# Attention layers in one pipeline: inverse transform, statistics from the row transform, roots on ScalarE

## Chip, cores, metric

One Trainium2 chip, eight NeuronCores, one launch of the same program on each. The time is the device time of the slowest core in microseconds. A core has TensorE (PE), VectorE (DVE), ScalarE (ACT), GpSimd (POOL) and the DMA queues that SyncE (SP) issues to. Each engine works through its own queue in order; they meet on semaphores.

## What is computed

An input of 2 x 32 images of 128 x 128 goes through four residual layers, each on a normalised x. The change touches layers 0 and 1, which have the same form (layer 0 adds biases and affine norms). Cut to what matters:

```
xn = inorm(xa)                              # xa = group-normalised x, one channel per image
k, q, v = three spectral layers of xn, 32 heads
av = softmax(q k^T / n) v                   # over the 32 images of a batch entry
p  = spectral_conv(av, P) + skip            # back to one channel
a  = inorm(p + xa, attn_w, attn_b)          # "attention"
an = inorm(a, norm2_w, norm2_b)
m  = gelu(inorm(spectral_conv(an, m0)) + s0*an)
m  = inorm(spectral_conv(m, m1)) + s1*m
x  = x + inorm(m, mon_w, mon_b) + a
```

`spectral_conv` is an rfft2, a product with complex weights on 64 x 33 modes, and an irfft2. `inorm` takes mean and variance over an image and divides by sqrt(var + 1e-5).

## The kernel before

Each core holds all 32 images of its batch entry, image rows on the 128 partitions, 128 columns an image. Images are worked on in groups of four (512 columns, one PSUM bank), NU = 8 groups. Two spectral convolutions follow each other, so a layer has NM = 16 group passes.

After the attention product (`rep`, L1004) the code of a layer has two parts.

First the inverse transform of p: for u in 0..8, TensorE makes zi (L1018, bank 4), ScalarE copies it (L764), TensorE makes p (L1027, bank 5), VectorE adds the skip into XA (L1325) and takes the image statistics (L395). The statistics of 16 images at a time go through a round: `pe_mean` (L322), `dve_var_in` (L339 to L342), `pe_var` (L328), a root on ScalarE (`act_std`, L333), reciprocal and factors on VectorE. `attention_factors` and `next_factors` do this for the attention norm and for norm2 behind it, with a second root (L772). `an` (L400, `scale_images`) then writes the normalised images to FF.

Then a pipeline of STEPS = NM + 10 = 26 steps, written out by hand on every engine. Group pass m is in step m for the first transform G (L1049, banks 0 and 4; ScalarE copies it with a negated extra half, L782 and L783), in step m + 1 for the second (L1062, L1063, two matmuls an image, banks 1 and 5), the product with the weights (L1413, L1414) and its sum on GpSimd (L663), in step m + 2 for zc (L1074, banks 2 and 6; copy L795), in step m + 3 for h (L1083, bank 3; copy L810), in step m + 4 for the statistics of h (L395). Every two passes have a "first" round for the norm inside the convolution; in step m + 7 VectorE scales h (L400) and adds the skip (L1395), and ScalarE does the gelu (L789). The second convolution's output has a "second" round; then ScalarE applies its factors (L803, `out_factors`, `out_ready`) and GpSimd adds into x (L670, `x_done`), which the next layer's group norm waits for. `plus_attention` (L1356) adds the attention part into x. `round_of` says which round is in which step.

The three `pe_mean` and `pe_var` kinds share bank 7.

## Time and profile before

| | us |
|---|---|
| median of 3 runs | 1098.46 |
| lowest, highest | 1095.97, 1177.16 |
| profiled execution | 1094.97 |
| its span, slowest core | 1093.2 |
| spans of the eight cores | 1082.9 to 1093.2 |

Busy time of the slowest core over the span: TensorE 794.8 us (73%), VectorE 649.9 (59%), ScalarE 274.7 (25%), GpSimd 318.7 (29%). The mean granted TensorE clock is 0.851 of 2.4 GHz. "L1049" is line 1049 of the kernel. The busy time of a group is the time in which at least one of its instructions ran; the mean is that of one instruction from start to end, so overlapping instructions have a mean above busy time over count. In a window row the columns are: length, busy time and instructions of each engine, granted clock as a share of full speed, busy share of the DMA engines, GB/s. The span's start is time zero.

### The profile page before, as it was taken

The numbers are of one execution on the slowest core, as the hardware profiler recorded it, in microseconds if no ns is written. First come the engines' busy times: TensorE is split into PE (matmuls) and PEld (weight loads), VectorE is DVE, ScalarE is ACT, GpSimd is POOL, SyncE is SP. The second block draws the span as 40 slices with busy tenths as digits, with TensorE's granted clock in tenths as the row PEclk, the third lists the DMA queues.
The fourth block names the chain that finished last, engine by engine and source line by source line (L and its number), as shares of the span: only waits on it lengthen the run. The fifth ranks groups of instructions, "written<-read, shape, count | busy, mean of one in ns | idle before, by whom it ended". The sixth has DMA issues, their size and how long they took to land.

```text
span 1093.2 us, 20214 instructions; the slowest of 8 cores (1082.9 to 1093.2 us)
## 1 busy us (share of the span) xinstructions
PE 794.8 (73%) x8188; PEld 588.4 (54%) x8188; DVE 649.9 (59%) x1732; ACT 274.7 (25%) x597; POOL 318.7 (29%) x438
## 2 busy tenths in 40 slices
PE   0357899989995117789998998307499999379656
PEld 0354666679994116465667998302144434259644
DVE  3868588678778685758968878772011211613332
ACT  0012112223763203101222475311111111063000
POOL 5953268601111692317860111230000000310000
PEclk9988899979995559689998999557789999789878
DMA  7047211110000005421100000029731210035771
GB/s 202 0 94 107 52 31 48 49 43 1 1 1 1 0 0 114 86 52 34 49 20 1 1 2 1 0 65 237 165 86 48 58 38 1 1 79 113 154 142 28
DMA packets 84522, 60.30 MB, mean 55 GB/s; under 512 B 49032, under 2 KB 69676, under 8 KB 84300
## 3 DMA queue, kind: packets, MB, share of 16 engines
q1 hardware_dynamic: 84429, 59.01, 24.5%
q8 instruction: 65, 1.06, 0.4%
q14 instruction: 28, 0.23, 0.1%
HBM read 47.17 MB, written 8.86 MB: 51 GB/s over the span
## 4 chain that ended last, share of the span: by engine, by line
PE 60%; DVE 25%; issue 5%; SPq 3%; ACT 3%; DMA 3%; POOL 1%; DVEq 0%; ACTq 0%
PE bank L1095 5%; PE bank L1004 5%; DVE columns L400 4%; PE bank L1113 4%; PE bank L971 4%; PE bank L1190 3%; PE bank L1049 3%; PE bank L1172 3%; DVE low_columns L395 3%; PE bank L949 3%; PE bank L1063 3%; PE bank L983 3%; PE bank L1062 3%; DVE low_columns L373 2%; DVE columns L1271 2%
## 5 line engine op out<-in xcount | busy, mean ns | idle before, releaser
L654 POOL TENSOR_TENSOR columns<-columns 128x128 f32<-128x128 f32 (+1 forms) x272 | 121.3, 448 | 74.2 <-DVE columns L1321 72.2
L1321 DVE TENSOR_TENSOR columns<-bank,columns 128x384 f32<-128x384 f32 (+1 forms) x272 | 126.5, 539 | 15.9 <-PE bank L971 15.8
L322 PE MATMUL bank<-low_columns 128*128 128x8 f32 (+2 forms) x136 | 27.2, 316 | 121.7 <-DVE low_columns L395 70.0
L1436 DVE SCALAR_TENSOR_TENSOR columns<-bank,columns 128x512 f32<-128x512 f32 x40 | 26.1, 689 | 143.1 <-ACT columns L821 143.1
L1095 PE MATMUL bank<-x_rows,up_mats 120*128 120x512 f32 x160 | 79.9, 644 | 32.5 <-DMA x_rows<-scratch_x 32.5
L322 PEld LDWEIGHTS bank<-low_columns 128*128 128x128 f32 x136 | 25.1, 261 | 125.2 <-DVE low_columns L395 73.2
L400 DVE TENSOR_SCALAR columns<-columns,low_columns 128x128 f32<-128x128 f32 x256 | 90.4, 429 | 0.8
L663 POOL TENSOR_TENSOR columns<-columns 128x264 f32<-128x264 f32 x32 | 24.5, 767 | 197.6 <-DVE columns L1414 183.1
L1095 PEld LDWEIGHTS bank<-x_rows,up_mats 120*128 120x128 f32 x160 | 30.7, 202 | 76.1 <-issue 62.0
L691 POOL MEMSET columns<- 128x12544 f32 x1 | 10.6, 10552 | 204.9 <-DVE low_columns L1441 204.9
L395 DVE BATCH_NORM_STATS2 low_columns<-columns 128x6 f32<-128x128 f32 x320 | 67.6, 279 | 1.2
L971 PE MATMUL bank<-columns,low_columns 96*128 96x384 bf16 (+1 forms) x272 | 63.4, 331 | 6.2 <-DVE columns L1321 2.0
L1004 PE MATMUL bank<-columns 128*32 128x128 f32 (+1 forms) x1632 | 58.0, 276 | 0.9 <-POOL columns L654 0.9
L1271 DVE TENSOR_TENSOR columns<-columns,bank 128x1024 f32<-128x1024 f32 x44 | 50.4, 1213 | 8.6 <-PE bank L929 8.6
L821 ACT ACTIVATE columns<-bank 128x512 f32<-128x512 f32 x40 | 22.1, 599 | 114.5 <-PE bank L1100 114.5
L1113 PE MATMUL bank<-columns 128*32 128x512 f32 x448 | 49.9, 594 | 0.0
L557 POOL TENSOR_TENSOR columns<-columns 128x576 f32<-128x576 f32 (+3 forms) x44 | 46.9, 1066 | 10.3 <-DMA columns<-in_vf 7.1
L1063 PE MATMUL bank<-low_columns,columns 128*128 128x66 f32 x256 | 49.7, 276 | 0.0
L1062 PE MATMUL bank<-low_columns,columns 128*128 128x66 f32 x256 | 49.4, 275 | 0.0
L1004 PEld LDWEIGHTS bank<-columns 128*32 128x32 f32 x1632 | 40.0, 110 | 13.4 <-ACT columns L755 9.2
L1049 PE MATMUL bank<-low_columns,columns 128*128 128x128 f32 x256 | 38.8, 302 | 7.1 <-ACT columns L789 3.9
L328 PE MATMUL bank<-low_columns 128*128 128x8 f32 (+2 forms) x136 | 28.6, 326 | 20.9 <-DVE low_columns L342 20.9
(184 smaller groups left out, 1642.3 us busy)
## 6 DMA issues: line engine op xcount, KB each, us to landing
x_rows<-scratch_x SPq DMA_DIRECT2D x24, 418.8 KB
columns<-in_w3r SPq DMA_DIRECT2D x12, 520.0 KB, 11.6
columns<-in_w3i SPq DMA_DIRECT2D x12, 520.0 KB, 13.5
columns<-scratch_xb SPq DMA_DIRECT2D x32, 192.0 KB
scratch_xn<-columns SPq DMA_DIRECT2D x2, 2048.0 KB, 10.2
columns<-scratch_xn SPq DMA_DIRECT2D x8, 512.0 KB, 10.3
low_columns<-in_w3r SPq DMA_DIRECT2D x4, 520.0 KB, 12.0
low_columns<-in_w3i SPq DMA_DIRECT2D x4, 520.0 KB, 13.6
```

Source lines behind the costliest of these rows:

```text
L395: last = nc.vector.bn_stats(sb[:, st + 6 * j:st + 6 * j + 6], sb[:, src + n * 128:src + n * 128 + 128])
L400: last = nc.vector.tensor_scalar(sb[:, dst + n * 128:dst + n * 128 + 128], sb[:, src + n * 128:src + n * 128 + 128], sb[:, s_at + n - n0:s ...
L654: nc.gpsimd.tensor_tensor(form(1), form(0), form(1), add).then_inc(S["comb_ready"], 1)
L971: mm(bank[REP[r]][:, 0:3 * KY * nk], sb[0:96, SEL:SEL + 512].bitcast(bf16)[:, 128 * c:128 * c + 128], moving, start=True, stop=True).then_ ...
L1004: last = mm(bank[3 + 3 * (kk % 2)][32 * r:32 * r + 32, n * part:n * part + n], sb[:, at_ + 32 * c:at_ + 32 * c + 32], at(BX + 384 * (k % N ...
L1049: last = mm(bank[(0, 4)[k % 2]][:, 128 * j:128 * j + 128], sb[:, o:o + 128], cst(C_FA, 128), start=True, stop=True)
L1062: mm(dst, sb[:, o:o + 128], cst(C_FB1, 66), start=True, stop=False)
L1063: last = mm(dst, sb[:, o + 64:o + 192], cst(C_FB2, 66), start=False, stop=True)
L1095: mm(bank[k % 4][:, :], up_mats[0:3 * RX, 128 * shifts:128 * shifts + 128], at_part(x_rows, BLK * (k % (2 * NB)) + 3 * shifts, [[NP_, 4], ...
L1113: last = mm(bank[4][32 * block_:32 * block_ + RY, :], back(1 if block_ == 0 else 0, dq), at(o, [[NP_, 4], [1, W]]), start=dq == 0, stop=dq ...
L1271: last = v.tensor_tensor(at(ZZ + 3072 * (k % 2) + 1024 * f, [[32, 32], [1, 32]]), at(X2 + NI * (j + KJ * f), [[0, 32], [1, 32]]), pat(j // ...
L1321: v.tensor_tensor(sb[:, o:o + n], bank[(0, 1, 2, 7)[c % 4]][:, 0:n], sb[:, x:x + n], mult).then_inc(S["bx_ready"], 1)
```

## The change

The 8 inverse steps and the 26 steps become one pipeline of STEPS = NM + AHEAD + 8 = 27 steps, AHEAD = 3: the inverse transform of group u is in step u, the first transform of pass m in step m + 3. The first convolution transforms XA itself, not `an`: its norm (scale s2, shift c2) is applied behind it, in the factors of h. `an` and both scalings of h on VectorE are gone; ScalarE applies scale and shift as it reads h from PSUM. The statistics of the "first" rounds are taken on zc's copy ZM (66 rows: cosine and sine rows of the row transform) and weighted by new constant columns, so the round is six matmuls in bank 4 and its factors are ready before h is made. G is copied once; the second transform makes two images on the halves of the partitions, the transform back takes them from the row halves with cosine and sine tables, and GpSimd negates a piece. ZM has four buffers; banks 0, 1 and the pair 2 and 6 are single. ScalarE takes every root in place in SBUF, from a VectorE copy. `plus_attention` is spread over steps 9 to 16.

```diff
-NCONST = C_EDGE + 2
+C_COS, C_SIN = C_EDGE + 2, C_EDGE + 130
+C_POWER, C_SPREAD, C_MEAN, C_HALF = (C_EDGE + 258 + i for i in range(4))
+NCONST = C_EDGE + 262
...
-        STEPS = NM + 10
+        AHEAD = 3
+        STEPS = NM + AHEAD + 8
...
+        def attention_round(i):
+            return step_of(i, 5, 4, 2)
+        def first_round(i):
+            return step_of(i, AHEAD + 4, 2, NM // 2)
+        def second_round(i):
+            return step_of(i, AHEAD + 16, 2, NU // 2)
...
+        z, t = SP + 198 * (k % 2), 132 * (k % 2)
+        tt(at(z + 33, [[99, 2], [1, 66]]), at(T1 + t, [[66, 2], [1, 66]]), at(T2 + t, [[66, 2], [1, 66]]), add)
+        nc.gpsimd.tensor_scalar(at(z, [[99, 2], [1, 33]]), at(z + 66, [[99, 2], [1, 33]]), -1.0, None, mult).then_inc(S["sp_ready"], 1)
...
+def root(L, kind, k):
+    at_, n = power_at(kind, k)
+    if kind in ("again", "first"):
+        act.wait_ge(S["power_in"], len(MADE) * L + MADE.index((kind, k)) + 1)
+    else:
+        act.wait_ge(S["std_ready"], (4 + NU // 2) * L + (3 if kind == "attention" else 5) + k)
+    r = sb[:, at_:at_ + n]
+    nc.scalar.activation(r, r, ACT.Sqrt, bias=sb[:, EPSC:EPSC + 1]).then_inc(S["rstd_ready"], 1)
...
+    if 0 <= i - AHEAD - 5 < NM:
+        m = i - AHEAD - 5
+        k = L * NM + m
+        o = HH + 512 * (m % NU)
+        f = 8 * (m // 2 % 2) + 4 * (m % 2)
+        act.wait_ge(S["h_psum"], k + 1)
+        act.wait_ge(S["first_factors"], (L * NM + m) // 2 + 1)
+        for n in range(4):
+            last = nc.scalar.activation(sb[:, o + 128 * n:o + 128 * n + 128], bank[(3, 5)[m % 2]][:, 128 * n:128 * n + 128], ACT.Identity,
+                                        bias=sb[:, C3 + f + n:C3 + f + n + 1], scale=sb[:, S3 + f + n:S3 + f + n + 1])
+        last.then_inc(S["h_ready"], 1)
...
+    for kind, k in powers(i):
+        if kind in ("again", "first"):
+            root(L, kind, k)
...
+        nc.scalar.activation(sb[:, GR + 512 * (k % 3):GR + 512 * (k % 3) + 512], bank[0][:, :], ACT.Copy).then_inc(S["ga_ready"], 1)
+    if 0 <= i - AHEAD - 6 < NU:
+        u = i - AHEAD - 6
+        act.wait_ge(S["pre_gelu"], L * NU + u + 1)
+        nc.scalar.activation(sb[:, FF + 512 * u:FF + 512 * u + 512], sb[:, HH + 512 * u:HH + 512 * u + 512], ACT.Gelu).then_inc(S["gelu_ready"], 1)
...
+        for h in range(2):
+            last = nc.scalar.activation(at(ZM + 512 * (k % 4) + 128 * h, [[256, 2], [1, 128]], 0, 66),
+                                        pat((2, 6)[h], 0, [[128, 2], [1, 128]], 0, 66), ACT.Copy)
+        last.then_inc(S["zc_ready"], 1)
+    for kind, k in powers(i):
+        if kind in ("attention", "second"):
+            root(L, kind, k)
+    if second_round(i - 1) is not None:
...
+    g = first_round(i)
+    if g is not None:
+        pe.wait_ge(S["first_in"], L * NM // 2 + g + 1)
+        if g == 0:
+            pe.wait_ge(S["zi_ready"], NU * (L + 1))
         else:
+            pe.wait_ge(S["first_factors"], L * NM // 2 + g)
+        st = ST + 192 + 48 * (g % 2)
+        column = lambda c: at(CST + c, [[0, 128]], 0, 66)
+        for odd in range(2):
+            mm(bank[4][:, MEAN:MEAN + 8], column(C_MEAN), at(st + 1 + 3 * odd, [[6, 8]], 0, 66), start=odd == 0, stop=odd == 1)
+        for odd in range(2):
+            mm(bank[4][:, VAR:VAR + 8], column(C_POWER), at(VS + 80 + odd, [[2, 8]], 0, 66), start=odd == 0, stop=False)
+        for odd in range(2):
+            last = mm(bank[4][:, VAR:VAR + 8], column(C_SPREAD), at(st + 2 + 3 * odd, [[6, 8]], 0, 66), start=False, stop=odd == 1)
+        last.then_inc(S["first_psum"], 1)
...
+        for pair in range(2):
+            for ri in range(2):
+                for half in range(2):
+                    o = GR + 512 * (k % 3) + 128 * (2 * pair + half) + 64 * ri
+                    c = 66 * pair
+                    last = mm(bank[1][64 * half:64 * half + 64, c:c + 66], sb[:, o:o + 64], cst((C_FB1, C_FB2)[ri], 66),
+                              start=ri == 0, stop=ri == 1, skip_group_check=True)
...
+        if k >= 1:
+            pe.wait_ge(S["zc_ready"], k)
+        for pair in range(2):
+            for ri in range(2):
+                for half in range(2):
+                    o, c = SP + 198 * (k % 2) + 99 * pair + 33 * (1 - ri), 128 * pair
+                    last = mm(bank[(2, 6)[half]][0:66, c:c + 128], sb[64 * half:64 * half + 64, o:o + 66], cst((C_COS, C_SIN)[ri], 128, 64 * half, 64 * half + 64),
+                              start=ri == 0, stop=ri == 1, skip_group_check=True)
...
+def first_stats(m):
+    k = L * NM + m
+    dve.wait_ge(S["zc_ready"], k + 1)
+    st = ST + 192 + 48 * (m // 2 % 2)
+    for j in range(4):
+        last = v.bn_stats(at(st + 24 * (m % 2) + 6 * j, [[1, 6]], 0, 66), at(ZM + 512 * (k % 4) + 128 * j, [[1, 128]], 0, 66))
+    if m % 2 == 0:
+        return
...
+    hf, again, further = (attention_round(i - d) for d in range(3))
+    if again is not None:
+        dve.wait_ge(S["rstd_ready"], power_of(L, "attention", again))
+        attention_again(16 * again)
+    if further is not None:
+        dve.wait_ge(S["rstd_ready"], power_of(L, "again", further))
+        next_factors(16 * further)
+    if first_round(i - 1) is not None:
+        first_factors(first_round(i - 1))
+    if second_round(i - 1) is not None:
+        second_factors(second_round(i - 1))
+    if 0 <= i - AHEAD - 6 < NM:
+        m = i - AHEAD - 6
+        h, f = HH + 512 * (m % NU), FF + 512 * (m % NU)
+        dve.wait_ge(S["h_ready"], L * NM + m + 1)
+        if m < NU:
+            for n in range(4 * m, 4 * m + 4):
+                last = v.scalar_tensor_tensor(col(HH + 128 * n, 128), col(XA + 128 * n, 128), col(MS2 + n, 1), col(HH + 128 * n, 128), mult, add)
             last.then_inc(S["pre_gelu"], 1)
...
+    if hf is not None:
+        dve_var_in(dve, 16, ST + 96 * hf, 16 * hf)
+    if second_round(i) is not None:
+        q = second_round(i)
+        dve_var_in(dve, 8, ST + 48 * (q % 2), 48 + 8 * (q % 2))
+    if first_round(i) is not None:
+        first_var(first_round(i))
...
+    if 0 <= i - AHEAD - 2 < NM:
+        first_stats(i - AHEAD - 2)
+    if hf is not None:
+        dve.wait_ge(S["var_ready"], rounds["rstd"] + 1)
+        v.tensor_copy(col(AV + 16 * hf, 16), bank[7][:, VAR + 16 * hf:VAR + 16 * hf + 16])
+        dve_var_out(dve, 16, 16 * hf)
+    if second_round(i) is not None:
+        q = second_round(i)
+        dve_var_out(dve, 8, 48 + 8 * (q % 2))
+    if AHEAD + 6 <= i < AHEAD + 6 + NU:
+        plus_attention(i - AHEAD - 6)
```

The names: `first_var` is one VectorE operation that reads the round's variances from bank 4 and signals `power_in`; `first_factors` is a reciprocal and three small operations that signal `first_factors` to ScalarE's h; `attention_again` is reciprocal, `affine` and two products that make the variance for the second root; `next_factors` makes s2, c2 and four derived columns (seven operations); `second_factors` is reciprocal, `affine` and one addition. VectorE's copies behind the attention and second rounds go through `dve_var_out`. The order in a step is the order of the lines.

## Rows read from the trace of the kernel before

**Rows 1.** stages of the second attention layer: busy time (instructions), granted clock, DMA
```profile
core 7: us, PE busy (x) PEld busy (x) DVE busy (x) ACT busy (x) POOL busy (x), PEclk, DMA share, GB/s
568.00:717.00 149.00, 112.22 (x882) 107.57 (x881) 115.69 (x447) 73.10 (x142) 22.84 (x27) 0.84 0.00 1
568.00:586.00 18.00, 16.55 (x134) 14.89 (x134) 11.11 (x38) 5.52 (x11) 0.00 (x0) 1.00 0.00 1
586.00:593.00 7.00, 2.76 (x15) 2.34 (x13) 6.09 (x30) 1.92 (x5) 0.00 (x0) 0.54 0.00 0
...
611.00:674.00 63.00, 59.45 (x513) 58.31 (x512) 51.31 (x194) 41.75 (x69) 8.35 (x11) 0.97 0.01 1
674.00:704.00 30.00, 13.43 (x73) 12.19 (x71) 25.26 (x110) 10.46 (x26) 5.80 (x5) 0.64 0.00 1
```

**Rows 2.** chain of waits, where the stretches of the two layers begin and end
```profile
215.85 1.10 PE bank L1018 x8
...
367.67 1.27 POOL low_columns L670
...
568.59 1.10 PE bank L1018 x8
...
715.20 1.27 POOL low_columns L670
```

**Rows 3.** groups of lines with shapes, second attention layer
```profile
line engine op names shapes xcount | busy us, mean ns | idle before us <-releasers
L395 DVE BATCH_NORM_STATS2 low_columns<-columns 128x6 f32<-128x128 f32 x128 | 27.5, 280 | 0.5
L400 DVE TENSOR_SCALAR columns<-columns,low_columns 128x128 f32<-128x128 f32 x96 | 27.2, 351 | 0.4
...
L803 ACT ACTIVATE columns<-columns,low_columns 128x128 f32<-128x128 f32 x32 | 12.9, 482 | 2.1 <-DVE low_columns L1388 2.1
...
L1356 DVE SCALAR_TENSOR_TENSOR low_columns<-columns,low_columns 128x128 f32<-128x128 f32 x32 | 10.7, 404 | 0.0
...
L782 ACT ACTIVATE columns<-bank 128x512 f32<-128x512 f32 x16 | 9.5, 596 | 6.1 <-PE bank L1049 6.1
...
L789 ACT ACT_TABLE_LOAD x5 | 6.4, 1283 | 0.1
...
L1325 DVE TENSOR_TENSOR columns<-bank,columns 128x512 f32<-128x512 f32 x8 | 5.5, 690 | 9.0 <-PE bank L1027 9.0
...
L333 ACT ACTIVATE low_columns<-bank,low_columns 128x8 f32<-128x8 f32 x12 | 3.2, 268 | 26.8 <-PE bank L328 26.8
...
L341 DVE TENSOR_TENSOR low_columns<-low_columns 128x16 f32<-128x16 f32 x12 | 2.1, 176 | 0.4
```

**Rows 4.** timeline of TensorE, first layer: one group at either clock
```profile
318.86 1.04 PE L1074 MATMUL bank<-low_columns,columns 128*66 128x128 f32 x8
319.74 1.05 PE L1083 MATMUL bank<-low_columns,columns 66*128 66x128 f32 x8
...
331.07 1.92 PE L1083 MATMUL bank<-low_columns,columns 66*128 66x128 f32 x8
332.98 1.02 PE L322 MATMUL bank<-low_columns 128*128 128x8 f32 x4
```

**Rows 5.** stretches of 4 us, first layer: granted clock against busy time
```profile
264.00:268.00 4.00, 2.42 (x22) 2.23 (x21) 3.23 (x15) 1.47 (x3) 0.16 (x1) 1.00 0.00 0
...
272.00:276.00 4.00, 4.00 (x21) 4.00 (x21) 3.82 (x16) 1.78 (x4) 0.00 (x0) 0.51 0.00 0
...
328.00:332.00 4.00, 3.54 (x17) 3.54 (x18) 3.74 (x15) 0.86 (x2) 0.00 (x0) 0.50 0.00 0
```

**Rows 6.** timeline of TensorE: column halves side by side
```profile
69.12 4.18 PE L889 MATMUL bank<-low_columns,columns 128*64 128x52 f32 x136 [0.69 <-ACT columns L711]
```

**Rows 7.** timeline of TensorE, third layer: row pieces side by side
```profile
838.14 3.72 PE L1095 MATMUL bank<-x_rows,up_mats 120*128 120x512 f32 x8
841.78 1.13 PE L1100 MATMUL bank<-x_rows,up_mats 40*128 40x512 f32 x4
```

More of the change, by code:

```diff
@@ L227, in build @@
         GR = XT
[L228 to L229 removed]
+        SP = GR + 3 * 512
+        T1, T2 = SP + 2 * 198, SP + 2 * 198 + 2 * 132
+        ZM = T2 + 2 * 132
+        assert ZM + 4 * 512 <= XC
         LN = GG
```

380 lines of the change are left out of this document (177 added, 203 removed).

## Prediction

> **What bounds the kernel now.** I read the stages of the span first, then the chain of waits, the groups of lines, and last the timelines of each queue. The change touches one stretch of each attention layer: from the first inverse matmul (L1018) to the last addition into x (L670). By the chain it runs from 215.85 to 367.67 + 1.27 = 368.9 and from 568.59 to 715.20 + 1.27 = 716.5: 153.1 and 147.9 us, 301.0 of the span of 1093.2 [rows 2]. The rest of the kernel keeps its instructions.
>
> Inside that stretch the stages have different limits [rows 1]. While the inverse transform runs (18 us) TensorE is 92% busy; then comes a gap in which the statistics of the attention output go round. In the middle 63 us TensorE is 94% busy at a granted clock of 0.97 and VectorE 81%: TensorE sets the pace. In the tail (30 us) VectorE is 84% busy and TensorE 45%. Over the layer VectorE has 115.7 of 149 us, TensorE 112.2, ScalarE 73.1. So a change that takes work from both and overlaps the stages could gain, if the queues let the engines run side by side. That last condition decides here.
>
> **What is removed.** On VectorE all 96 scalings (L400), 27.2 us [rows 3]: 32 made `an`, 64 scaled h. On TensorE the second transform's eight matmuls with 128-column weights become eight column halves. The only such halves in the trace are 136 instructions in 4.18 us [rows 6], 0.031 us each, so 16 of them take 0.5 us, against 1.8 us now, which I take as two groups of 0.9. A group of four full matmuls costs 319.74 - 318.86 = 0.88 us of issue and ends 1.05 after its start at full clock, 1.92 at half clock [rows 4]. The transform back (zc) becomes eight half-row matmuls in two banks. The third layer has such a pair: four instructions of 512 columns in 1.13 us, while eight full ones take 3.72 [rows 7], so the two rows' pieces lie side by side, and zc stays near 0.95. If they did not, it would be 1.8. Per step TensorE then needs 0.9 + 0.9 + 0.5 + 0.95 + half a statistics round of six small matmuls, 12 instructions. Four of those end after 1.02 at half clock [rows 4]; I take 2.75 for twelve at half and 1.25 at full. That is 3.8 us.
>
> **What is added.** ScalarE gets h: 64 Identity activations with scale and bias. The nearest row is 12.9 / 32 = 0.40 us each [rows 3]; back to back I take 0.385, 1.6 us per image group, between 0.30 (a quarter of two 512-column copies at 0.596) and 0.48 (their mean alone). Copies: one of 512 columns (0.60) for G, two of 256 for ZM (0.6 together). VectorE gets 32 scaled adds of 128 columns (10.7 / 32 = 0.33 each, 1.3 per group) where it had eight of 512, and per pair of groups three folding operations and a shorter factor chain. A small operation costs 0.18, 0.2 with its hand-over [rows 3]: factors 0.8, folding 0.56. The number of table loads stays 11 a layer by the order of calls (sqrt, gelu, sqrt, gelu twice, and so on), 1.28 us each [rows 3]. The 134 KB more of constants land while VectorE makes its first 6 us of statistics: nothing; uncovered, under 1 us.
>
> **What the new order makes of it.** There are 27 steps instead of 8 inverse steps, a gap and 26 steps. Each engine's queue is fixed, so I walk the waits. From step 9 to 16 VectorE's queue is: factors (even steps), scaled add, variance (odd steps), products, statistics of ZM, `plus_attention`. ScalarE's: h, root (odd), G copy, gelu, ZM copy. Two waits tie them in a ring. VectorE's `first_stats` in step i waits for the ZM copy of the same step, the last on ScalarE. In even steps ScalarE's h, its first, waits for `first_factors` of the same step; in odd steps its root waits for `first_var`, behind VectorE's scaled add. So the engines mostly alternate:
> even: factors 0.8, h 1.6, G 0.5, gelu 0.6, ZM 0.6, statistics and folding 1.4, `plus_attention` 1.3 = 6.8;
> odd: scaled add and variance 1.5, root 0.2, G 0.6, gelu table 1.3, gelu 0.6, ZM 0.6, statistics 0.8, `plus_attention` 1.3 = 6.9.
> Ten hand-overs add 0.3: 14.0 us for two steps, 7.0 a step, where the middle stage runs 4.4 to 5.2 now. VectorE's own work in the two steps is about 9, TensorE's 7.6: neither is the limit.
>
> TensorE matters through its clock. It starts each odd step when the folding ends, after about 6 us without work. In the trace 1.58 us idle (2.42 of 4 busy) is followed by 0.51 even at 4.00 of 4 busy, and at 3.54 of 4 it stays at 0.50, the 1.2 GHz level [rows 5]. So the burst begins at half clock: the round 2.6, its own step's G matmuls end at 3.9, 0.8 later than ScalarE wants them. Two steps: 14.8.
>
> The sum for a layer, counted from the first inverse matmul by the end of each step on VectorE. Steps 0 to 2 go as now, 2.0 us each. In steps 3 and 4 the first two G transforms join; step 4's additions end at 11.7. Step 5 has the first attention round: means 0.6, `dve_var_in` 0.7, variances 0.6, zc 1.1, ZM 0.65, statistics 0.8, behind the transforms: 18.8. Step 6 adds `attention_again` 1.3, addition and statistics 1.5 (0.69 and 4 x 0.215 [rows 3]), products 0.5, statistics and folding 1.4: 23.8. Step 7: `next_factors` 1.5, addition and statistics 1.5, root 0.3, G and ZM copies 1.1, statistics 0.8: 29.2. Step 8: factors 0.8, h 1.6, copies 1.1, statistics and folding 1.4: 34.3. Step 9 starts TensorE from an idle stretch: its first round 2.75, means of the second attention round 1.0, the variances behind G matmuls, zc at 8.7, ZM 0.65, statistics 0.8, root 0.4, `plus_attention` 1.3: 46.1. Step 10 to its folding: again 1.35, factors 0.8, h 1.6, root 0.25, G 0.5, table 1.3, gelu 0.6, ZM 0.6, statistics 1.4: 54.6. Steps 11 and 12: 14.0 and `next_factors`, which hides the late G: 69.7. Two pairs of 14.8 to step 16: 99.3. Step 17 has no gelu to hide TensorE at half clock (ZM copy done 6.1 after the folding, statistics 0.8), step 18 no `plus_attention`: 111.2. Steps 19 and 20, with the third kind of round: 122.1. Tail, at half clock: last first round 2.75, means 1.0, 0.7, variances 1.0 and copy 0.2; factors 0.8, h 1.6, `out` of two groups 3.1, which stands in front of the last h, that h 1.6, root 0.3, second factors 1.1, scaled add and statistics 1.65, one more round with its root 3.3, factors 1.15, eight Identities 3.2, the last addition 1.3: 24.9, end at 147.0.
>
> The first layer's inverse steps start at a lower clock, now 1.8 us slower than the second's: 148.8. Against 147.9 and 153.1 that is -0.9 and -4.3, together -5.2; I take -5.0.
>
> The profiled execution has 1094.97 (1.8 around its span) and would come to 1090.0; the median of the runs shown, 1098.46, is 3.5 above it, so I forecast **1093.5 us**.
>
> **Rivals.** (a) The clock holds at 2.4 GHz through the bursts, as it does for most of the middle stage now (0.97). Then step 9 saves 2.7, three pairs 0.8 each, steps 17 and 18 2.0, the tail 3.0: 10.1 a layer, 1073.3. For it: the ring's gaps are partly filled by h and zc of the even step. Against: 6 us without work each pair. (b) The clock stays at half. With all work at 1.92 a group TensorE reaches zc only 7.6 us into the odd step, a pair costs 15.9, and steps 17 to 20, where nothing else hides it, 6 more: 3.3 + 1.0 + 6.0 = 10.3 a layer, 1114, slower than before. It decides the sign once a pair costs over about 15.3. For it: 88% busy at 0.50 without a rise [rows 5]. (c) TensorE's tile changes cost. If zc's halves run one after another and each change of shape shows the 0.17 us between a group's issue and its end [rows 4], a step with its three changes costs 0.9 + 3 x 0.17 = 1.4 more; on the path in about half of the steps 4 to 20 only, some 7 us a layer in all where the ScalarE part does not cover it: 1107. Against: the next shape starts 0.08 before the first ends [rows 7]. The Trainium skill, TensorEngine Tiling (Array Packing), Key Properties, says that changing the tiling mode drains the engine, and each step here has three of them; by that rule (c) would be the case. (d) The ring is looser than I read and VectorE's own 4.5 us a step sets the pace in steps 9 to 16: 40 us instead of 66, 1041. Against it stand the two waits in the code.
>
> **Chances.** Forecast 0.45 (its own range 1084 to 1103), (a) 0.22, (b) 0.15, (c) 0.08, (d) 0.10. The range 1072 to 1114 holds all but (d) and parts of (a) and (b), some 0.8. A difference of 2% (22 us) is what can be told from none. Under 1076.5: (d) and over half of (a), 0.22. Over 1120.4: (b) and (c) together, 0.10. Within: 0.68.
>
> **What would show it.** Right: no L400 in the stretch; steps 9 to 16 at 7.0 to 7.5 us; ScalarE idle before the h of even steps on `first_factors` and before the first roots on VectorE; VectorE idle before the statistics of ZM on ScalarE; TensorE below 60% busy there with a clock between 0.5 and 0.8; layers of 145 to 150 us. Wrong: steps of 5 us with VectorE above 90% busy (d); a G transform in halves above 0.7 us or zc above 1.3 at full clock (c); Identities from PSUM nearer 0.28 than 0.385, which would take 0.4 from each pair.

## The result, and the profile after

The changed kernel takes 1111.15 us (median of 4, 1110.44 to 1111.83) against 1098.29 for the kernel before: ratio **1.0124, 95% interval 1.0104 to 1.0144**. It is 1.2% slower, where 0.4% faster was forecast (1093.5), and lies inside the range. Executions in which one die ran at a lower clock are left out of every ratio; of the last kernel below, two of four were.

The profiled execution took 1110.64, its slowest core 1108.8. The eight spans are 1090.2 to 1108.8, before 1082.9 to 1093.2. The chain of waits of the kernel after, first inverse matmul and last addition into x of both layers (start, duration):

```profile
215.11 1.19 PE bank L1085 x8
...
369.95 1.27 POOL low_columns L709
...
571.68 1.99 PE bank L1085 x8
...
735.41 1.27 POOL low_columns L709
```

The two stretches take 156.1 us (215.11 to 371.22) and 165.0 (571.68 to 736.68), where [rows 2] gave 153.1 and 147.9. That is 20.1 more; the span grew by 15.6, as this core spent 4.6 less behind its second layer (1108.8 - 736.7 = 372.1, before 1093.2 - 716.5 = 376.7). Over all cores the layers take 153.2 to 165.0 us, against 147.9 to 153.1. Averaged over the eight cores of the profiled executions, both layers together take 315.4 us after and 301.5 before: the slowest core lost 20.1, the average core 13.9.

The stretches of the second layer of the kernel after answer to [rows 1]: the whole, steps 0 to 6, 7 and 8, 9 to 16, 17 to 20, and the tail.

```profile
core 7: us, PE busy (x) PEld busy (x) DVE busy (x) ACT busy (x) POOL busy (x), PEclk, DMA share, GB/s
571.00:737.00 166.00, 132.79 (x1042) 121.16 (x1041) 89.11 (x384) 82.55 (x188) 24.19 (x41) 0.67 0.00 1
571.00:601.00 30.00, 27.75 (x246) 25.81 (x245) 15.09 (x61) 10.29 (x20) 2.55 (x6) 0.83 0.01 2
601.00:618.00 17.00, 15.75 (x116) 14.33 (x115) 8.29 (x37) 5.57 (x15) 1.69 (x4) 0.60 0.00 1
618.00:684.00 66.00, 53.78 (x440) 48.74 (x440) 34.91 (x158) 38.54 (x80) 6.76 (x16) 0.69 0.01 1
684.00:711.00 27.00, 23.20 (x192) 20.73 (x192) 17.71 (x75) 13.09 (x35) 3.80 (x7) 0.68 0.00 1
711.00:737.00 26.00, 12.31 (x52) 11.54 (x52) 13.12 (x57) 15.05 (x41) 9.39 (x8) 0.50 0.00 0
```

VectorE fell from 115.7 us to 89.1, as the change says. TensorE rose from 112.2 of 149 us to 132.8 of 166, with the granted clock from 0.84 to 0.67. Busy time by clock is 94 before and 89 after: TensorE has a little less to do and is busy 20.6 us longer with it. In the middle stage it had 0.97; no stretch here is above 0.83.

The groups of the second layer after, with shapes, against [rows 3]:

```profile
line engine op names shapes xcount | busy us, mean ns | idle before us <-releasers
...
L818 ACT ACTIVATE columns<-bank,low_columns 128x128 f32<-128x128 f32 x64 | 24.1, 461 | 17.7 <-DVE low_columns L1458 10.1 <-DVE low_columns L1462 5.8 <-PE bank L1077 1.8
...
L1425 DVE BATCH_NORM_STATS2 low_columns<-columns 66x6 f32<-66x128 f32 x64 | 13.9, 276 | 29.2 <-ACT columns L847 29.2
...
L1503 DVE SCALAR_TENSOR_TENSOR columns<-columns,low_columns 128x128 f32<-128x128 f32 x32 | 9.1, 344 | 0.0
L1478 DVE SCALAR_TENSOR_TENSOR low_columns<-columns,low_columns 128x128 f32<-128x128 f32 x32 | 9.0, 340 | 0.0
...
L1108 PE MATMUL bank<-low_columns 66*128 66x8 f32 x32 | 6.1, 301 | 18.1 <-DVE low_columns L1433 18.1
```

ScalarE's 64 Identities wait 17.7 us in all, mostly for the factors of VectorE (L1458, L1462). VectorE waits 29.2 us for the ZM copy (L847) ahead of its statistics, TensorE 18.1 for the folding (L1433). So the ring that the prediction read from the code is there.

To compare with the walk I take, in each layer and core, the time from the first inverse matmul (L1085) to the end of the folding (L1433 on VectorE's timeline) in each even step. This table is worked out from the timelines:

| us | 6 | 8 | 10 | 12 | 14 | 16 | 18 | 20 | end |
|---|---|---|---|---|---|---|---|---|---|
| forecast, second layer | 23.8 | 34.3 | 54.6 | 69.7 | 84.5 | 99.3 | 111.2 | 122.1 | 147.0 |
| after, core 7, first | 27.6 | 38.6 | 56.6 | 71.8 | 87.1 | 102.4 | 116.1 | 130.6 | 156.1 |
| after, core 7, second | 28.9 | 46.2 | 66.2 | 82.1 | 97.3 | 112.7 | 124.8 | 139.3 | 165.0 |
| h_late_fill, core 7, first | 27.6 | 38.6 | 54.9 | 69.7 | 81.9 | 94.2 | 105.9 | 118.5 | 144.7 |
| fill_to_first_round, core 7, first | 25.0 | 36.0 | 54.0 | 69.8 | 85.6 | 98.9 | 112.9 | 128.1 | 153.6 |
| h_late_fill_all, core 7, second | 25.0 | 36.0 | 52.2 | 65.9 | 78.1 | 91.4 | 103.1 | 115.9 | 142.1 |

The timeline of TensorE in the kernel after, core 7, second layer, steps 7 and 8:

```profile
600.64 0.61 PE L1108 MATMUL bank<-low_columns 66*128 66x8 f32 x4 [0.83 <-DVE low_columns L1433]
...
602.29 2.05 PE L1131 MATMUL bank<-low_columns,columns 128*128 128x128 f32 x8
604.27 1.15 PE L1143 MATMUL bank<-low_columns,columns 128*64 128x66 f32 x16
605.35 1.97 PE L1159 MATMUL bank<-low_columns,columns 64*66 64x128 f32 x16
607.25 2.07 PE L1077 MATMUL bank<-low_columns,columns 66*128 66x128 f32 x8
609.12 1.92 PE L1094 MATMUL bank<-low_columns,columns 66*128 66x128 f32 x8
610.83 1.91 PE L1131 MATMUL bank<-low_columns,columns 128*128 128x128 f32 x8
```

This is the worst place. The small round begins at 2.4 GHz (0.61), then four G matmuls take 2.05 us, the 1.2 GHz level, and zc, h and the inverse matmuls follow one another without a gap at 1.9 to 2.1 each. Steps 7 and 8 take 17.3 us here and 11.0 in the first layer. By the chain of waits TensorE alone is on the path from the round at 600.64 to the end of zc at 615.6. The same wait of 0.83 us stands in layers in which the clock does not fall. Core 3, first layer, which ends step 8 at 36.0:

```profile
241.82 0.61 PE L1108 MATMUL bank<-low_columns 66*128 66x8 f32 x4 [0.83 <-DVE low_columns L1433]
...
243.18 1.14 PE L1131 MATMUL bank<-low_columns,columns 128*128 128x128 f32 x8
```

A pair of steps further on, the longer pieces of the chain of waits of core 0 (steps 15 and 16):

```profile
656.38 0.61 PE bank L1108 x4
...
658.04 1.92 PE bank L1131 x8
...
660.60 1.28 ACT L840
...
661.89 0.63 ACT columns L840
662.52 0.55 ACT columns L847 x2
...
663.30 0.66 DVE low_columns L1425 x3
663.96 1.04 DVE low_columns L1478 x4
...
666.64 0.36 ACT columns L818
...
668.80 0.53 ACT columns L847 x2
...
669.36 0.88 DVE low_columns L1425 x4
...
670.96 0.79 PE bank L1108 x4
```

Read it with the prediction's ring: the round, G at 1.92, table load and gelu, the ZM copy (which needs zc, whose end at 662.06 by TensorE's timeline is 0.5 before the gelu's), statistics, `plus_attention`, factors, ScalarE's h, ZM copy, statistics, and the next round at 670.96. The pair took 14.6 us.

### The profile page after: what moved, and what is told of

It reads as the page before. It is cut to its first block, busy times and chain, and to the rows that moved or that the text cites. A ratio compares the mean times of both kernels' runs of the same rounds, so it can differ in the third digit from the quotient of the medians.

```text
span 1108.8 us, 20909 instructions; the slowest of 8 cores (1090.2 to 1108.8 us)
## 1 busy us (share of the span) xinstructions
PE 814.4 (73%) x8508; PEld 596.3 (54%) x8508; DVE 597.5 (54%) x1616; ACT 292.2 (26%) x689; POOL 320.9 (29%) x470
## 3 DMA queue, kind: packets, MB, share of 16 engines
q1 hardware_dynamic: 84429, 59.14, 23.8%
## 4 chain that ended last, share of the span: by engine, by line
PE 56%; DVE 25%; ACT 7%; issue 5%; SPq 3%; DMA 3%; POOL 1%; DVEq 0%; ACTq 0%
PE bank L1172 5%; PE bank L1058 5%; PE bank L1190 4%; PE bank L1025 4%; DVE columns L415 3%; PE bank L1249 3%; PE bank L1267 3%; PE bank L1131 3%; PE bank L1003 3%; PE bank L1159 2%; PE bank L1037 2%; DVE low_columns L388 2%; DVE columns L1348 2%; SPq L563 2%; PE bank L983 2%
## 5 line engine op out<-in xcount | busy, mean ns | idle before, releaser
L1398 DVE TENSOR_TENSOR columns<-bank,columns 128x384 f32<-128x384 f32 (+1 forms) x272 | 126.6, 537 | 17.2 <-PE bank L1025 17.1
L595 POOL TENSOR_TENSOR columns<-columns 128x132 f32<-128x132 f32 (+4 forms) x76 | 61.5, 809 | 236.5 <-DVE columns L1536 226.7
L332 PE MATMUL bank<-low_columns 128*128 128x8 f32 (+2 forms) x72 | 17.1, 359 | 93.3 <-DVE low_columns L388 52.5
L332 PEld LDWEIGHTS bank<-low_columns 128*128 128x128 f32 x72 | 15.7, 303 | 94.7 <-DVE low_columns L410 41.9
L1425 DVE BATCH_NORM_STATS2 low_columns<-columns 66x6 f32<-66x128 f32 x128 | 27.7, 276 | 55.9 <-ACT columns L847 55.9
L818 ACT ACTIVATE columns<-bank,low_columns 128x128 f32<-128x128 f32 x128 | 48.1, 461 | 35.1 <-DVE low_columns L1458 20.2
L1077 PE MATMUL bank<-low_columns,columns 66*128 66x128 f32 x256 | 48.5, 350 | 0.0
L1159 PE MATMUL bank<-low_columns,columns 64*66 64x128 f32 x512 | 48.0, 343 | 0.0
L1131 PE MATMUL bank<-low_columns,columns 128*128 128x128 f32 x256 | 46.6, 341 | 0.0
L1077 PEld LDWEIGHTS bank<-low_columns,columns 66*128 66x128 f32 x256 | 41.9, 249 | 6.8 <-issue 6.8
L1025 PEld LDWEIGHTS bank<-columns,low_columns 96*128 96x128 bf16 x272 | 21.9, 99 | 41.3 <-DVE columns L1398 34.8
```

What stands on the lines that cost most here:

```text
L595: link(nc.gpsimd.tensor_tensor(o, a, b_, op), gp, "pool")
L818: last = nc.scalar.activation(sb[:, o + 128 * n:o + 128 * n + 128], bank[(3, 5)[m % 2]][:, 128 * n:128 * n + 128], ACT.Identity, bias=sb[: ...
L1025: mm(bank[REP[r]][:, 0:3 * KY * nk], sb[0:96, SEL:SEL + 512].bitcast(bf16)[:, 128 * c:128 * c + 128], moving, start=True, stop=True).then_ ...
L1077: last = mm(bank[(3, 5)[m % 2]][:, 128 * j:128 * j + 128], sb[0:66, o:o + 128], cst(C_D, 128, 0, 66), start=True, stop=True)
L1131: last = mm(bank[0][:, 128 * j:128 * j + 128], sb[:, o:o + 128], cst(C_FA, 128), start=True, stop=True)
L1159: last = mm(bank[(2, 6)[half]][0:66, c:c + 128], sb[64 * half:64 * half + 64, o:o + 66], cst((C_COS, C_SIN)[ri], 128, 64 * half, 64 * half ...
```

## Experiments

Two causes compete. Ring: the waits between VectorE and ScalarE set the pace, so a shorter ring gives the time back. Clock: TensorE stands idle between bursts, falls to 1.2 GHz and is then the last to be ready, so work in its idle time gives it back. The changes below are to the kernel after; ratios are to the kernel before, timed beside it. "Extra matmuls" are matmuls whose result nobody reads. Where the slowest core hides what a change does to the others, I give the mean of the eight spans, averaged over the executions that count: it is 1102.3 us for the kernel after.

**h_late.** ScalarE's block of h goes from the head of the step to behind the ZM copy.

```diff
-  if 0 <= i - AHEAD - 5 < NM:  ... h ...       # first in ScalarE's step
   ... root, G copy, gelu, ZM copy ...
+  if 0 <= i - AHEAD - 5 < NM:  ... h ...
```

> In every step ScalarE makes h after the G copy, the gelu and the copy ZM, instead of ahead of them. Theory ring (the fixed order makes ScalarE and VectorE alternate): the h of an even step no longer holds the copy ZM back until VectorE's factors are there, so a pair of steps falls from 15.3 us to 11 to 13 and a layer loses 8 to 14 us; time 1083 to 1095. Theory clock alone (TensorE at 1.2 GHz limits each pair): TensorE has 13 to 15 us of work a pair at that clock, the pair stays above 14.5 and the time within 5 us of 1111. Theory tiles (changes of tile shape hold TensorE): no change.

Measured: 1098.36, ratio 1.0021 (0.9997 to 1.0044). Some 11 of the 13 us came back. A pair fell from 15.3 to some 14 (core 1, first layer: steps 10 to 16 in 41.8 us), and steps 9 and 10 from 18.0 to 17.1. The mean of the spans is 1088.5. The pair lies between the 11 to 13 us of the ring alone and the 14.5 of the clock alone, and the time is above the ring's 1095: neither theory alone gives it.

**plus_early.** `plus_attention` goes ahead of `first_stats` on VectorE, into its wait for the ZM copy.

```diff
+  if AHEAD + 6 <= i < AHEAD + 6 + NU: plus_attention(i - AHEAD - 6)
   if 0 <= i - AHEAD - 2 < NM: first_stats(i - AHEAD - 2)
-  if AHEAD + 6 <= i < AHEAD + 6 + NU: plus_attention(i - AHEAD - 6)
```

> VectorE's plus_attention of steps 9 to 16 stands ahead of the statistics of ZM instead of behind them, where VectorE waits 1.7 to 2.1 us for ScalarE. Theory ring: 1.05 us of each of 8 steps goes off the ring, 8 us a layer, time 1094 to 1097. Theory clock alone: the burst only starts earlier in relation to ScalarE, gain under 5 us in all.

Measured: 1108.12, ratio 1.0114 (1.0062 to 1.0166), not told apart from the change itself, and far from the ring's 1094 to 1097. Yet the pairs are shorter: in core 1, first layer, steps 10 to 16 took 43.5 us, 14.5 a pair where the kernel after has 15.3, and over all layers a pair takes 14.1 instead of 15.4. The mean of the spans is 1096.7, 5.6 less. The slowest core does not show it: in the profiled execution four of the 16 layers had steps 7 and 8 at 15.7 to 17.3 us (three in the kernel after), and cores 2 and 3, which came last, reached their first inverse matmul 7 to 13 us behind the others.

**h_late_plus_early.** Both edits.

> Both moves together. Theory ring: what they give adds up in part, since VectorE's own 9 us a pair come near: pair 10 to 11.5 us, time 1070 to 1085, below the kernel before. Theory clock: TensorE's work at 1.2 GHz, about 14 us a pair, holds the pair above 13, time above 1095.

Measured: 1099.39, ratio 1.0027 (1.0006 to 1.0048): no more than h_late alone, in the mean of the spans too (1087.7 and 1088.5). It is not that `plus_attention` is covered: the pairs take 13.4 us on average instead of 13.9, but steps 17 to 20 take 26.4 instead of 25.2. Why they do is not shown.

**filler10.** Ten extra matmuls of 128 columns on TensorE ahead of the small round of each odd step from the second round on, in the time in which it waits for the folding.

```diff
   g = first_round(i)
   if g is not None:
+      if g >= 1:
+          pe.wait_ge(S["first_factors"], L * NM // 2 + g)
+          for _ in range(10):
+              mm(bank[4][:, 384:512], cst(C_FA, 128), cst(C_E, 128), start=True, stop=True)
       pe.wait_ge(S["first_in"], L * NM // 2 + g + 1)
```

> Ten matmuls of 128 columns that nothing reads, into bank 4, ahead of TensorE's wait for the folded statistics in the odd steps from 9 on (2.2 us at 2.4 GHz, 4.3 at 1.2), where it waits 1.7 to 3.9 us. Theory clock: the burst behind the wait starts at 2.4 GHz more often, 0.8 us a pair and 2 to 4 us in steps 17 to 20 come back, 4 to 8 us a layer, time 1095 to 1103. Theory ring: at most 1 us a pair, time 1103 to 1111. If the filler delays the round itself, the time rises by up to 5.

Measured: 1100.65, ratio 1.0040 (1.0020 to 1.0059). Work added to the engine that is 80% busy made the kernel 9 us faster. The granted clock of the cores is 0.84 to 0.86, where it was 0.82 to 0.84.

**start_fill.** Eleven extra matmuls at the start only.

```diff
+  for _ in range(4): mm(bank[0][:, 0:128], ...)
   to_rows(NKP - 1)
+  for _ in range(4): mm(bank[0][:, 0:128], ...)
   pe.wait_ge(S["sy_ready"], NKP * (L + 1))
   ...
+      if i == 1:
+          for _ in range(3): mm(bank[0][:, 0:128], ...)
```

> The changed kernel with eleven extra matmuls of 128 columns on TensorE whose results nobody reads: four before and four after the last to_rows of the comb, three before the second inverse matmul. They fill the waits of 0.4 to 0.7 us there. In the profile of the changed kernel the fold of step 8 ends 36.0, 38.6 or 45.3 us after the first inverse matmul, by the level of the clock in the first steps. Clock theory: the start runs at 2.4 GHz in every core, step 8 ends at 36.0 in both layers, 2.6 us off in the first and up to 9 off in the second of the slowest core: 1103, five to ten below the changed kernel. Ring theory (only the waits between VectorE and ScalarE in steps 9 to 16 matter): the start was not late by them, 1111, no change, or 1113 by the extra work.

Measured: 1115.3, ratio 1.0152 (1.0118 to 1.0185). Step 6 ended at 25.0 in all 16 layers (before this edit at 25.0 to 28.9), so the start ran as the clock theory said. But step 8 ended at 36.0 in one, at 37.5 in twelve and at 40.7 to 42.3 in three: the fall only came later. The forecast of 1103 missed, and so did the ring's 1111 to 1113. The mean of the spans is 1102.0, no change. In the profiled execution both layers together took 2.6 us less on average (312.8), but the rest of the kernel 8.0 more (792.7 against 784.7). Eight of the eleven stand ahead of the first inverse matmul, where the table does not count them, and cost 0.7 us a layer there (core 0: 1.34 us instead of 1.01 from the last matmul group to the first inverse matmul, 0.35 more ahead of that group). The stretch between the two layers takes 194 to 203 us in the cores of these kernels; what the other 6.6 us come from is not shown.

**h_late_fill_start.** h behind the copy, ten extra per odd step, eleven at the start.

> The three edits together: ScalarE's h behind its ZM copy, ten extra matmuls before the small round of each odd step from the second on, and the eleven extra ones at the start. Both causes hold: the 12 us of h behind the copy (1098.4 where the kernel before had 1095.9), 4 more from TensorE's clock in the pairs, 4 to 9 from the start: 1086, ratio 0.99, faster than both kernels. Ring alone: nothing beyond h behind the copy, 1098, ratio 1.002. Filler alone was worth 9 and h_late 12; if the two were the same time seen twice, the sum of these is 1098 less the start, 1093.

Measured: 1084.22, ratio 0.9883 (0.9861 to 0.9905), faster than both kernels. TensorE's and ScalarE's timelines of core 0 in steps 15 and 16:

```profile
643.92 0.61 PE L1119 MATMUL bank<-low_columns 66*128 66x8 f32 x4 [1.13 <-DVE low_columns L1444]
...
645.28 1.14 PE L1142 MATMUL bank<-low_columns,columns 128*128 128x128 f32 x8
...
646.97 1.10 PE L1170 MATMUL bank<-low_columns,columns 64*66 64x128 f32 x16
...
652.61 2.40 PE L1109 MATMUL bank<-low_columns 128*128 128x128 f32 x20
656.26 0.61 PE L1119 MATMUL bank<-low_columns 66*128 66x8 f32 x4 [1.25 <-DVE low_columns L1444]
```

```profile
648.36 0.63 ACT L828 ACTIVATE columns<-columns 128x512 f32<-128x512 f32 x1
648.90 0.63 ACT L835 ACTIVATE columns<-bank 66x256 f32<-66x256 f32 x2
649.42 1.49 ACT L847 ACTIVATE columns<-bank,low_columns 128x128 f32<-128x128 f32 x4
```

G takes 1.14 us where it took 2.06, zc is done 4.2 us behind the start of the round instead of 5.7, ScalarE makes h in its wait, and the pair, from round to round, takes 12.3 us instead of 14.6 (643.92 to 656.26; the row at 652.61 is the extra work).

**h_late_fill.** The same without the eleven at the start.

> h behind the ZM copy and ten extra matmuls before the round of each odd step, without the eleven at the start, which alone brought nothing (start_fill 1.0152 against 1.0124 for the changed kernel). If the start is made up for later by waiting, this is as fast as the three together: ratio 0.988 to 0.992. If the start matters once the rest is quick, its 2.6 us in the first layer and 2 to 9 in the second are missing here: 0.993 to 0.998. Ring and clock as one cause (the sum of the two edits is no more than the larger): 1.002.

Measured: 1086.11, ratio 0.9908 (0.9873 to 0.9943). So the two causes are separate: h_late brought 1.0%, the extra matmuls 0.8%, both together 2.2% (1.0124 to 0.9908). What the start adds (0.9883) is inside the intervals; the means of the spans are 1077.7 without it and 1075.2 with it.

**h_on_vector.** One part undone: h is made by VectorE from PSUM, behind its statistics, ahead of `plus_attention`.

```diff
-  ... ScalarE's h ...
+  dve.wait_ge(S["h_psum"], k + 1)
+  ... first_factors wait; s3, c3: column n of scale and shift ...
+  for n in range(4):
+      last = v.tensor_scalar(col(o + 128 * n, 128), bank[(3, 5)[m % 2]][:, 128 * n:128 * n + 128], s3, c3, mult, add)
+  last.then_inc(S["h_ready"], 1)
```

> One part undone: h is written by VectorE straight from PSUM (four operations of 128 columns with scale and bias, some 0.28 us each by the scalings of the kernel before), behind its statistics and ahead of plus_attention, and ScalarE has no h. Ring theory: the 1.6 us of ScalarE leave the chain of even steps as with h behind the copy, and VectorE's 1.1 in its place lies beside ScalarE's copies of the next step: 1098 to 1102. If VectorE's own queue set the pace, each of 16 groups of both layers would cost 1.1 more than with h behind the copy: 1098 + 35 = 1130, above the changed kernel. If TensorE's clock alone did, no change: 1111.

Measured: 1122.49, ratio 1.0244 (1.0193 to 1.0295). A pair takes 16.1 us (core 5, first layer: steps 10 to 16 in 48.4). On average over all layers it takes 15.9, 2.1 above h_late; the two h of a pair take some 1.3 us each on VectorE (four from PSUM in 1.36, core 5), where 1.1 was expected. My ring theory took them as covered and missed; VectorE's work between its statistics and the next factors lies in the ring, too. The range for a pace set by VectorE's own queue, 1130, missed as well. So giving h to ScalarE is better than leaving it on VectorE in this place; that it stands at the head of ScalarE's step is a loss.

**no_gelu.** Identity for Gelu, so that no table is changed. This kernel leaves out the gelu.

```diff
-  nc.scalar.activation(FF..., HH..., ACT.Gelu)
+  nc.scalar.activation(FF..., HH..., ACT.Identity)
```

> The changed kernel with Identity where ScalarE had Gelu, which leaves the gelu out of what is computed, so that ScalarE changes its table between Gelu and Sqrt no more. Ring theory: a load of 1.28 us stands in front of the gelu in each odd step and one before the root, of which at least the first is on the chain of VectorE and ScalarE: four pairs and two layers make 10 to 20 us less, 1091 to 1101. Clock theory: TensorE's 1.2 GHz burst covers the odd step's load, and only what the even steps lose shows: under 4 us less, 1107 to 1111.

Measured: 1107.97, ratio 1.0088 (1.0058 to 1.0119), 3 us less, as the clock theory had it, though the interval overlaps that of the change; the mean of the spans is 1098.0, 4.3 less. The load of 1.28 us ahead of the gelu stands on the chain of waits above, yet taking it away brings little: the ZM copy behind it has to wait for zc, which ends 0.5 us before the gelu there and becomes the last. In core 0, first layer, without the loads, ScalarE waits for zc instead:

```profile
310.89 0.65 ACT L847 ACTIVATE columns<-bank 66x256 f32<-66x256 f32 x2 [1.35 <-PE bank L1159]
```

The two paths are nearly of one length. What both together would give, no loads and the clock held, was not run.

**second_twice.** Each second transform (L1143) is issued twice over the same place.

> The changed kernel with each second transform in column halves issued twice (the second time over the first, so the result is the same). Costs 0.62 us a group at full clock and 1.08 at half, 16 groups a layer. If TensorE's burst is on the path in every step: 32 times 0.6 to 1.1, 19 to 35 us more, 1130 to 1146. If it is on the path in the odd steps and in steps 3 to 8 only, half of that: 1120 to 1128. If only the waits between VectorE and ScalarE set the pace: under 5 more, 1111 to 1116.

Measured: 1122.62, ratio 1.0241 (1.0195 to 1.0287), 11.5 us more, inside what was expected (1120 to 1128) if TensorE is on the path in the odd steps and in steps 3 to 8 only.

**all_fill20.** The three edits with twenty extra matmuls and `plus_attention` early.

> The three edits with twenty extra matmuls in place of ten, and plus_attention ahead of the statistics. If TensorE's clock still costs (three of seven four-microsecond stretches after an odd step's start lie at 0.50 to 0.83 with ten), ratio 0.980. If twenty are more than the wait holds (20 matmuls are 4.4 us at full clock, and TensorE waits 3.5 to 4.2 us for the folding), the round starts late and it is slower than with ten: 0.990 to 0.995.

Measured: 1094.58, ratio 0.9989 (0.9967 to 1.0011), slower than either forecast. The pairs shrink, to 12.7 us on average from 13.2, but steps 9 and 10 took 18.6 instead of 16.2, steps 17 to 20 took 26.4 instead of 24.4 and the tail 27.3 and 29.0 in the two layers instead of 25.7. The extra work can end after the folding: in step 17 of core 0 (second layer) the folding ends at 658.52 and the round starts at 660.04. Twenty are too many there; how much of the loss is due to `plus_attention`, which moved in the same edit, is not separated (with h_late alone, moving it left the time as it was).

**before_gap_fill.** The kernel before with 21 extra matmuls in its gap, seven ahead of the second attention round's means, seven ahead of its variances, seven behind.

> The kernel before with 21 extra matmuls of 128 columns in the gap between its inverse transform and its middle stage: seven ahead of the second attention round's means, seven ahead of its variances, seven behind them. If the half clock in that gap costs there too, the round's four-instruction groups fall from 1.04 to 0.62 us and the first 3.6 us of the middle stage from 1.92 a group to 1.06: 2 to 3 us a layer, ratio 0.995. If TensorE waits there for VectorE whatever its clock, no change, or slower by what the extra ones delay: 1.000 to 1.003.

Measured: 1102.71, ratio 1.0045 (1.0023 to 1.0067): slower, above both forecasts (0.995, and 1.000 to 1.003). The old order gains nothing from it in this form; whether fewer would help was not tried.

**fill_to_first_round.** start_fill with six more, two ahead of the first attention round's variances, four ahead of the first small round in step 7.

```diff
+  if g == 0:
+      pe.wait_ge(S["zi_ready"], NU * (L + 1))
+      for _ in range(4): mm(bank[4][:, 384:512], ...)
   ...
+  if attention_round(i) == 0:
+      for _ in range(2): mm(bank[6][:, 384:512], ...)
```

> The changed kernel with the eleven extra matmuls at the start, two ahead of the first attention round's variances and four ahead of the first small round (step 7), where TensorE waits 0.4 and 0.8 us. In the slowest core's second layer TensorE fell to 1.2 GHz just behind that wait and steps 7 and 8 took 17.3 us, against 11.0 to 12.5 in the others. If the short waits ahead of the fall make it fall: step 8 ends at 36.0 to 38 in all 16 layers, no stretch of 17 us, and the slowest core loses 5 to 8 us against start_fill: 1106 to 1109. If they do not: some layers still end step 8 at 41 or later, 1111 to 1116 as before.

Measured: 1109.14, ratio 1.0104 (1.0079 to 1.0128). Step 8 ended at 36.0 in all 16 layers. TensorE's timeline in core 7, the same steps as above (the first row is the extra work):

```profile
597.36 1.11 PE L1109 MATMUL bank<-low_columns 128*128 128x128 f32 x8
598.35 0.61 PE L1119 MATMUL bank<-low_columns 66*128 66x8 f32 x4
...
599.71 1.14 PE L1142 MATMUL bank<-low_columns,columns 128*128 128x128 f32 x8
600.78 0.69 PE L1154 MATMUL bank<-low_columns,columns 128*64 128x66 f32 x16
601.40 1.10 PE L1173 MATMUL bank<-low_columns,columns 64*66 64x128 f32 x16
602.43 1.16 PE L1081 MATMUL bank<-low_columns,columns 66*128 66x128 f32 x8
603.42 1.06 PE L1101 MATMUL bank<-low_columns,columns 66*128 66x128 f32 x8
604.32 1.06 PE L1142 MATMUL bank<-low_columns,columns 128*128 128x128 f32 x8
```

G takes 1.14 us, not 2.05. With the start filled alone three layers still fell (G at 2.06 in core 4 behind the same wait of 0.83); with the six more none does. So the short waits ahead of the small round (0.83 us in core 7, after 0.36 at the variances) are needed for the fall in steps 7 and 8. They are not enough for it, as core 3 above shows; what decides between the layers is not shown. The time is 6 us below start_fill, as expected, but only 2 below the change, which the intervals do not tell apart, and the mean of the spans is 1101.4 against 1102.3. Pairs (15.1 us), steps 9 and 10 (18.9 and 19.7) and steps 17 to 20 (28.5) hardly changed or grew.

**h_late_fill_all.** h_late_fill_start with these six.

> The three edits together (h behind the copy, ten extra matmuls per odd step, eleven at the start) plus the six of the run before this one. If the early waits are the cause of the fall, step 8 ends at 36.0 in nearly all layers where it was 37.5, 1.5 a layer less than the three edits: 1081, ratio 0.985. If those extra ones only lengthen TensorE's queue: 1084 to 1086, ratio 0.989.

Measured: ratio 0.9845 (0.9819 to 0.9870), its profiled execution 1081.12 us, the fastest of all: 1.5% below the kernel before, 2.8% below the change. The stretches of its second layer, core 7: the whole, steps 0 to 6, 7 and 8, 9 to 16, 17 to 20, the tail (columns as above).

```profile
555.00:698.00 143.00, 123.22 (x1202) 113.80 (x1201) 87.90 (x386) 81.18 (x187) 24.25 (x43) 0.85 0.01 1
555.00:580.00 25.00, 24.92 (x260) 23.37 (x260) 14.48 (x58) 10.01 (x19) 2.56 (x6) 1.00 0.01 2
580.00:592.00 12.00, 12.00 (x139) 11.22 (x139) 9.32 (x43) 4.07 (x11) 1.69 (x4) 1.00 0.00 1
592.00:647.00 55.00, 49.40 (x526) 45.00 (x524) 34.74 (x159) 38.39 (x80) 6.77 (x16) 0.94 0.01 2
647.00:671.00 24.00, 23.86 (x216) 21.92 (x216) 15.77 (x71) 11.37 (x32) 2.54 (x6) 0.74 0.00 1
671.00:698.00 27.00, 13.05 (x70) 12.29 (x68) 13.58 (x60) 17.35 (x47) 10.69 (x11) 0.56 0.00 0
```

Steps 0 to 8 stand at a clock of 1.00 and TensorE, its extra matmuls included, is busy 12.00 of 12 us in steps 7 and 8, with no time left in which it waits. Step 8 ends at 36.0 in all 16 layers, and the layers take 139.0 to 145.1 us. Against h_late_fill (0.9908) the seventeen extra matmuls up to step 7 are worth 0.6%: the time lost there counts once the rest is quick.

## Why the prediction was wrong

**By terms, core 7.** Against the table's forecast the first layer is 9.1 us late, the second 18.0: 27.1, less the 1.8 that the prediction had added for the first layer's start, 25.3. The profiled execution is 20.6 above the 1090.0 forecast for it; the rest of the kernel took 4.6 less.

| us late, by stretch | first | second |
|---|---|---|
| steps 0 to 8 | 4.3 | 11.9 |
| steps 9 to 16 | -1.2 | 1.5 |
| steps 17 to 20 | 5.4 | 3.8 |
| tail | 0.6 | 0.8 |

**The step that failed first: "Steps 0 to 2 go as now ... Step 8: 34.3".** The walk took steps 3 to 8 by the waits of VectorE and ScalarE and gave TensorE the clock of the old inverse stage, 1.00 [rows 1]. Measured, TensorE is the path in steps 7 and 8 of core 7's second layer: five groups in each step, a round in step 7, and hardly a gap. At full clock throughout, step 8 ends at 36.0 (all layers of fill_to_first_round, and core 3's first layer of the kernel after, which has no extra matmul), so 1.7 us are the walk's own; the other 2.6 (first layer) and 10.2 (second) are clock: the kernel after reaches step 8 at 38.6 and 46.2. For the inverse steps the prediction had 1.8 us of lost clock, in the first layer only; for the rest it looked for the loss only from step 9 on.

**The second: "step 17 has no gelu to hide TensorE at half clock ... Steps 19 and 20 ... 122.1".** Right in kind, 22.8 us forecast, 28.2 and 26.6 measured. With the clock partly held and h moved they are 24.3 (h_late_fill, core 7, first) and 24.5 (h_late_fill_all, second), so 3.9 of 5.4 us late, and 2.1 of 3.8, are these two causes.

**Right in kind: the pairs.** 14.8 a pair forecast (15.1 for the first), 15.2 to 15.8 in core 7: the waits of the ring are those that were read from the code. That steps 9 to 16 come out within 1.5 us is in part luck: in the first layer steps 9 and 10 took 18.0 us where 20.3 were forecast, and the three pairs together 1.1 more than forecast. But "the burst begins at half clock: the round 2.6" is only in part so: in core 0 the round ran at full clock (0.61) and the clock fell behind it, with G at 2.06. The sum is nearly the same: by TensorE's timeline G ends 3.6 us behind the folding, 3.9 forecast. ScalarE's h costs 1.51 for four, 0.38 each (0.385 taken). The second transform in halves issues in 0.62 us at full clock (0.5 taken), the scaled adds take 1.13 (1.3). The prediction entered the 1.6 us of h in the ring, which is where h_late found them. (The terms listed for steps 6 to 8 and for the tail add to 0.1 to 0.3 us less than the totals printed; nothing hangs on it.)

**The rivals.** (a), the clock holds, is out: 0.67, not 1.

(b), the clock stays at half, came nearest, 1114: a pair took 15.2 to 15.8 in core 7, on its mark of about 15.3, and its 6 us in steps 17 to 20 were 5.4 and 3.8. That its time is 3 us from the measured one is luck: no pair of core 7 reached its 15.9, and it lacked the place where most was lost, the steps up to 8 (16.2 of the 27.1 us).

(c), changes of tile cost, holds in one half. Its marks were a second transform above 0.7 us or zc above 1.3, and the rows of fill_to_first_round, at full clock, have 0.62 and 1.03 from start to start (600.78, 601.40, 602.43): zc's row halves do lie side by side. But each change of shape shows. h behind zc takes 0.99 to the next group (602.43 to 603.42), the inverse group behind an equal shape 0.90 (603.42 to 604.32). By the starts of the single matmuls, from the last of one group to the last of the next at full clock, h takes 1.08 us behind zc and 0.89 goes to a full group behind an equal shape, so 0.19 is the change; zc takes 0.98, of which 0.88 by the spacing inside it, and the second transform 0.67, of which 0.46. That is 0.5 us for the three changes of a step, what (c) took for them (3 x 0.17); the 0.9 that (c) added for zc's halves one after another is not there. The Trainium skill, TensorEngine Tiling (Array Packing), Key Properties, says that a change of tiling mode drains the engine; the trace agrees in that every change costs time, 0.10 to 0.21 us here, though by the profile's modelled ends the next shape starts 0.07 before the last matmul ends. The forecast took 0.9, 0.5 and 0.95 for h, second transform and zc, 0.4 less than these three; over the steps up to 8 that would make up most of the 1.7 us of the walk's own, which is an estimate that no run tests.

(d), a looser ring, is out by the 29.2 us that VectorE waits for the ZM copy.

**The chances.** Faster by over 2% had 0.22, slower by over 2% 0.10; the result is neither. Between -5 and +13 us the sign hung on steps 0 to 8 and 17 to 20, for the first of which the prediction had no rival. Shown by runs: that h's place costs 1.0%, that TensorE's idle time ahead of the odd steps' rounds costs 0.8% more, that the two add, and that steps 7 and 8 are late only where short waits ahead of them are left unfilled. Not shown: how the time late in steps 17 to 20 divides between h and clock, what decides in which layers the clock falls, and why the rest of the kernel outside the two stretches took 4.6 us less in this core.

## What to carry to other kernels

Cutting work does not pay if it turns a stage that one engine sets into a ring of three that take turns: add to the sum that TensorE will run much of what is left at 1.2 GHz, and look for this at every wait of the new order, the sub-microsecond ones ahead of a dense stretch too. In a ring, put ahead of each hand-over only what the next engine waits for; what is needed a step later goes behind it. Where TensorE has idle time ahead of a burst, unread matmuls that fit into it are a cheap test of what the clock costs. Ten in each odd step were a gain here; twenty were too many, and 21 in the gap of the kernel before were a loss. Look at the mean of all cores beside the slowest one, or a gain in most cores is missed.

## What was new about the hardware

- The clock can fall behind waits of under 1 us. In steps 5 to 7 TensorE was busy but for 0.36, a gap of 0.8 us between inverse matmuls and round, and small rounds; it then ran at 1.92 us a group for some 13 us though it had no gap in them (602.29 to 615.5). Six extra matmuls in these waits (1.3 us), with the eleven at the start, kept 2.4 GHz to the end of step 8 in all 16 layers. Behind the same waits the clock held in most layers without them. The Trainium skill, TensorE: Matmul & The Clock Gate, in its section "HAM oscillation — how this bites in real kernels", tells of a loop whose wait throttles the engine anew in each pass; the pairs of steps agree: behind a wait of 3.53 us G takes 2.06 us, and with ten extra matmuls in the wait 1.14.
- The times come in steps, not a spread: for the end of step 8 the same few values recur from kernel to kernel, 36.0, 37.5, 38.6, 42.2 and 45.3 us above all. The slowest of 8 cores is what counts, so one core in the worst case sets the time: plus_early shortened the mean of the spans by 5.6 us and gained nothing that could be told.
- Work that nobody reads made a kernel faster: 140 extra matmuls, ten in each of seven steps of two layers, brought 9 us alone.
- A change of tile shape on TensorE costs 0.10 to 0.21 us at full clock in this trace, 0.5 for the three of a step.
